# Softmax sums on four column groups, and their inverse written to both partition halves

**Profile.** One profiled execution on the slowest core, in us unless ns is written; L12 is line 12 of the kernel. 1 busy time (PEld: TensorE's weight loads), 2 busy tenths in 40 slices (PEclk: granted clock), 3 DMA queues, 4 the chain that ended last, 5 costly groups with the idle time before them and its releaser, 6 DMA issues.

```text
span 418.5 us, 9900 instructions
## 1 busy us (share of the span) xinstructions
PE 383.1 (92%) x3698; PEld 276.6 (66%) x3698; DVE 307.4 (73%) x924; ACT 237.4 (57%) x352; POOL 239.7 (57%) x338
## 2 busy tenths in 40 slices
PE   3789999999999999999999999799999999998821
PEld 1587677776777767777677777667876865544410
DVE  0667888778887788887887788784536636789896
ACT  2356655566566665576655665464321356787941
POOL 3368785566655666666656667375825422132775
PEclk9989999999999999999999999899999999999985
DMA  7112011010103100000000000000000000000001
GB/s 254 22 8 53 3 17 27 4 8 5 5 4 80 26 1 3 2 4 3 1 2 2 2 3 2 0 2 3 3 0 2 2 2 0 2 2 2 25 27 52
DMA packets 41568, 6.96 MB, mean 17 GB/s; under 512 B 38320, under 2 KB 40240, under 8 KB 41392
## 3 DMA queue, kind: packets, MB, share of 16 engines
q1 hardware_dynamic: 41520, 6.32, 9.4%
HBM read 5.12 MB, written 1.05 MB: 15 GB/s over the span
## 4 chain that ended last, share of the span: by engine, by line
PE 77%; DVE 11%; ACT 6%; issue 3%; DMA 1%; SPq 0%; POOLq 0%; POOL 0%; DVEq 0%; ACTq 0%
PE banks L178 14%; PE banks L152 14%; PE banks L220 10%; PE banks L704 7%; PE banks L197 5%; PE banks L136 4%; PE banks L158 4%; PE banks L171 4%; PE banks L748 3%; PE banks L761 3%; PE banks L169 2%; PE banks L727 2%; ACT probs L292 1%; DVE unused L358 1%; PE banks L684 1%
## 5 line engine op out<-in xcount | busy, mean ns | idle before, releaser
L292 ACT ACTIVATE probs<-banks 128x768 f32<-128x768 f32 (+1 forms) x96 | 84.9, 885 | 106.4 <-PE banks L158 106.4
L358 DVE CUSTOM_DVE_ANT_0 unused<-banks,neg_mask 128x512 bf16<-128x512 f32 (+3 forms) x256 | 112.6, 487 | 27.6 <-PE banks L136 26.2
L457 POOL TENSOR_SCALAR_AFFINE_SELECT probs<-probs 128x256 f32<-128x256 f32 x128 | 51.1, 412 | 104.7 <-ACT probs L292 101.4
L178 PE MATMUL banks<-probs,v_nat 128*64 128x256 f32 (+3 forms) x512 | 74.5, 433 | 0.0
L178 PEld LDWEIGHTS banks<-probs,v_nat 128*64 128x64 f32 x512 | 36.6, 137 | 45.3 <-issue 40.4
L903 POOL TENSOR_TENSOR rstd<-var_e,halves 128x4 f32<-128x4 f32 (+1 forms) x16 | 14.4, 898 | 60.1 <-DVE var_e L979 59.8
L152 PE MATMUL banks<-q_hi,k_hi 64*128 64x256 f32 (+3 forms) x256 | 44.1, 336 | 1.6 <-ACT probs L292 1.6
L367 DVE SCALAR_TENSOR_TENSOR q_lo<-banks,bias_qk,q_hi 128x512 fp32r<-128x512 f32 x32 | 24.0, 751 | 28.4 <-ACT q_hi L311 28.4
L158 PE MATMUL banks<-shift,ones_r 64*128 64x256 f32 (+3 forms) x256 | 41.9, 320 | 1.5 <-DMA shift<-neg_max 1.5
L152 PE MATMUL banks<-q_lo,k_hi 64*128 64x256 f32 (+3 forms) x256 | 42.2, 322 | 0.0
L152 PE MATMUL banks<-q_hi,k_lo 64*128 64x256 f32 (+3 forms) x256 | 42.1, 321 | 0.0
(11 more groups left out here) (125 smaller groups left out, 833.9 us busy)
## 6 DMA issues: line engine op xcount, KB each, us to landing
shift<-neg_max SPq DMA_DIRECT2D x256, 0.5 KB, 2.0
attn_t<-w_qkv SPq DMA_DIRECT2D x1, 1344.0 KB, 7.2
attn_t<-xT SPq DMA_DIRECT2D x4, 256.0 KB, 7.4
x_s<-x_nat SPq DMA_DIRECT2D x1, 1024.0 KB, 5.0
wo_s<-wo SPq DMA_DIRECT2D x1, 512.0 KB, 4.2
out<-y_out SPq DMA_DIRECT2D x2, 256.0 KB, 2.8
out<-y_out SPq DMA_DIRECT2D x4, 128.0 KB, 1.7
neg_mask<-causal SPq DMA_DIRECT2D x1, 256.0 KB, 4.0
```

Source lines behind the costliest of these rows:

```text
L178: last = mm(o_ps[HALF[h], j * T:S], v_nat[:, v // 2 % 2, j, v % 2, HALF[h]], p_of(v, j, h, 0, S - j * T), start=(j == 0), stop=(j == NT - 1))
L292: nc.scalar.activation(probs[:, v % 2, AT[j]:AT[j] + 2 * n].rearrange("p (h s) -> p h s", h=2), st[:, :, 0:n], ACT.Exp, scale=D ** -0.5).t ...
L358: last = V.tensor_tensor_reduce(out=unused[:, h, at:at + n], in0=mx[:, h, at:at + n], in1=neg_mask[:, S - n:S], scale=-1.0, scalar=3.0e38, ...
L457: return nc.gpsimd.affine_select(out=blk, in_=blk, compare_op=ALU.is_ge, fill=0.0, base=0, pattern=pattern + [[1, T]], channel_multiplier=-1)
```

**Old kernel.**

| what | value |
|---|---|
| time, median of 3 runs (lowest, highest) | 421.7 us (421.54, 421.75) |
| profiled execution: time, span | 420.25 us, 418.5 us |
| busy share of the span: PE, DVE, ACT, POOL | 92%, 73%, 57%, 57% |
| PE busy in 180 to 220 us, granted clock there | 39.89 of 40.00 us, 1.00 |
| chain of the end: PE, DVE, ACT | 77%, 11%, 6% |
| L169, first sums of two successive units on the chain | 189.25 us, 197.88 us |
| L367, low half of q of two successive units | 197.54 us, 206.14 us |
| L398, corrected inverse, mean of one (60 to 270 us) | 0.691 us |
| L328, L332, logarithm and exponential, mean of one | 0.597 us, 0.631 us |

**Task.**

```python
q = jnp.einsum('bse,hed->bhsd', x, Wq) + bq[None, :, None, :]
k = jnp.einsum('bse,hed->bhsd', x, Wk) + bk[None, :, None, :]
v = jnp.einsum('bse,hed->bhsd', x, Wv) + bv[None, :, None, :]
scores = jnp.einsum('bhsd,bhtd->bhst', q, k) / jnp.sqrt(jnp.float32(64))
scores = jnp.where(causal, scores, -jnp.inf)
attn = jax.nn.softmax(scores, axis=-1)
out = jnp.einsum('bhst,bhtd->bhsd', attn, v)
out = out.transpose(0, 2, 1, 3).reshape(B, 512, 16 * 64) @ Wo + bo
```

**Patch.** The sums go to four groups of 32 columns of the PE array instead of two of 64: two groups take query columns 0 to 255 and two take 256 to 511, so that `su` is 256 columns wide instead of 512. The logarithm, the exponential and the residual (`inverse`'s first operation, in place in the bank) are then 256 columns wide. The corrected inverse is written by four operations of 64 partitions and 256 columns, two of them from one half of the partitions to the other, because the weighted values still need 512 columns. In `weigh` each head's 64 columns become two groups of 32; the rows of `wo` and `b_v` are reordered to match on the host.

```diff
--- before.py
+++ after.py
@@ -11,6 +11,10 @@
 PAIRS = H // 2
 UNITS = PAIRS * B
 HALF = [slice(0, D), slice(D, 2 * D)]
+Q = D // 2
+
+
+QUARTER = [slice(Q * g, Q * (g + 1)) for g in range(4)]
 C = 77
 F = 128
 
@@ -57,8 +61,8 @@
         shift = sb("shift", [128, 2, S], f32r)
         probs = sb("probs", [128, 2, 2560])
         p_sum = sb("p_sum", [128, 2, 2, S - T])
-        ln_sum = sb("ln_sum", [128, S])
-        r_near = sb("r_near", [128, S])
+        ln_sum = sb("ln_sum", [128, S // 2])
+        r_near = sb("r_near", [128, S // 2])
         r_neg = sb("r_neg", [128, S])
         ones64 = sb("ones64", [128, D])
         ones_r = sb("ones_r", [128, 128], f32r)
@@ -69,7 +73,7 @@
         mx = banks[:, 2:4, :]
         aux = [banks[:, 4, :], banks[:, 5, :]]
         o_ps = banks[:, 6, :]
-        su = banks[:, 7, :]
+        su = banks[:, 7, 0:S // 2]
 
         x_in = [sem(f"x_in{b}") for b in range(B)]
         w_in, w_rest_in, const_in = sem("w_in"), sem("w_rest_in"), sem("const_in")
@@ -160,23 +164,29 @@
                 last.then_inc(st_done, 1)
 
             def sums(v):
+
                 pe.wait_ge(added, 4 * v + 4)
                 if has(v + 2):
                     pe.wait_ge(v_out, v + 3)
                 elif v:
                     pe.wait_ge(o_out, v)
                 for h in (0, 1):
-                    mm(su[HALF[h], 0:T], ones64[:, :], p_of(v, 0, h, 0, T), start=True, stop=True)
+                    mm(su[QUARTER[h], 0:T], ones64[:, 0:Q], p_of(v, 0, h, 0, T), start=True, stop=True)
                 for h in (0, 1):
-                    last = mm(su[HALF[h], T:S], ones64[:, :], p_sum[:, v % 2, h, :], start=True, stop=True)
+                    mm(su[QUARTER[2 + h], :], ones64[:, 0:Q], p_sum[:, v % 2, h, T:3 * T], start=True, stop=True)
+                for h in (0, 1):
+                    last = mm(su[QUARTER[h], T:2 * T], ones64[:, 0:Q], p_sum[:, v % 2, h, 0:T], start=True, stop=True)
                 last.then_inc(sum_done, 1)
 
             def weigh(v):
+
                 pe.wait_ge(masked, 3 * v + 3)
                 for j in range(NT):
-                    for h in (0, 1):
-                        last = mm(o_ps[HALF[h], j * T:S], v_nat[:, v // 2 % 2, j, v % 2, HALF[h]], p_of(v, j, h, 0, S - j * T),
-                                  start=(j == 0), stop=(j == NT - 1))
+                    for part in (0, 1):
+                        for h in (0, 1):
+                            last = mm(o_ps[QUARTER[2 * part + h], j * T:S],
+                                      v_nat[:, v // 2 % 2, j, v % 2, h * D + part * Q:h * D + (part + 1) * Q],
+                                      p_of(v, j, h, 0, S - j * T), start=(j == 0), stop=(j == NT - 1))
                 last.then_inc(o_done, 1)
 
             def values(v, part):
@@ -395,8 +405,12 @@
                 dve.wait_ge(err_out, v + 1)
                 if v:
                     dve.wait_ge(o_out, v)
-                V.scalar_tensor_tensor(out=r_neg[:, :], in0=su, scalar=2.0, in1=r_near[:, :],
-                                       op0=ALU.subtract, op1=ALU.mult).then_inc(neg_out, 1)
+                for rows in (0, 1):
+                    for n in (0, 1):
+                        last = V.scalar_tensor_tensor(
+                            out=r_neg[HALF[(n + rows) % 2], n * S // 2:(n + 1) * S // 2], in0=su[HALF[n], :], scalar=2.0,
+                            in1=r_near[HALF[n], :], op0=ALU.subtract, op1=ALU.mult)
+                last.then_inc(neg_out, 1)
 
             def normalise(v):
                 b, p = place(v)
@@ -1101,6 +1115,7 @@
 
     g = {k: np.asarray(v) for k, v in inputs.items()}
     pairs = lambda w: w.transpose(1, 0, 2).reshape(E, PAIRS, 2 * D).transpose(1, 0, 2)
+    quarters = lambda w: w.reshape(PAIRS, 2, 2, Q, -1).transpose(0, 2, 1, 3, 4).reshape(PAIRS, 2 * D, -1)
     x = g["x"]
     bf = g["L0_ffn_kernel"].dtype
     mask = np.zeros((T, S), np.float32)
@@ -1109,11 +1124,11 @@
         "xT": x.reshape(B * S, E).T,
         "w_qkv": np.stack([pairs(g["L0_attn_W" + n]) for n in "qkv"], 2).transpose(1, 0, 2, 3),
         "b_qk": np.stack([g["L0_attn_b" + n].reshape(PAIRS, 2 * D).T for n in "qk"], 1),
-        "b_v": g["L0_attn_bv"].reshape(PAIRS, 2 * D).T,
+        "b_v": quarters(g["L0_attn_bv"])[:, :, 0].T,
         "causal": mask,
         "ident": np.eye(128).astype(bf),
         "x_nat": x.reshape(B, NT, T, E).transpose(2, 0, 1, 3),
-        "wo": g["L0_attn_Wo"].reshape(PAIRS, 2 * D, E).transpose(1, 0, 2),
+        "wo": quarters(g["L0_attn_Wo"]).transpose(1, 0, 2),
         "b_o": np.broadcast_to(g["L0_attn_bo"], (128, E)),
         "ctx_t": g["ctx_1024"].transpose(2, 0, 1),
         "w_x": np.stack([g["L0_xattn_W" + n].T for n in "qkvo"], 1),
```

**Forecast.** TensorE and, just as tightly, a loop through VectorE were taken to bound the 8.6 us slot. Loop: -0.29 + 0.74 - 0.15 = +0.30 us, less slack about 0.15; over some 29 slots +4.4 us: 426 us, range 418 to 431.

**Effect.** The kernel now needs 1.9% more time.

The changed kernel takes 430.0 us (428.69 to 430.39, four runs) beside 421.73 us before: a ratio of 1.0186, 95% interval 1.0157 to 1.0214, so about 8 us slower.

What follows compares the result with a forecast made beforehand.

Steps and rivals of the forecast that it cites:

- TensorE would gain 0.43 us a slot: Attention sums on TensorE: with four column groups at once, from 0.91 us to about 0.48 before the weighting starts.
- the 8.2 forecast for TensorE alone: Attention slot if only TensorE bound it: about 8.2 us instead of 8.6, 13 us less in all.
- The weighting would not suffer: Weighting on TensorE: streams as many columns per group as before, so it stays near 2.3 us.
- VectorE's loop would grow past its slack: Loop through VectorE, TensorE and ScalarE: +0.30 us, less slack of about 0.15; TensorE waits and its gain is lost.
- The wait was forecast at the maxima: TensorE's second maxima step: TensorE would wait there for VectorE's first maxima of the next unit, losing its gain.
- The residual would shrink by 0.29 us: Residual on VectorE, the inverse's first operation: from 0.70 to about 0.41 us, -0.29 in the loop.
- the wait of 0.17 ahead of it would go: VectorE's wait for the inverse: 0.17 us would go as ScalarE's two operations shrink, entered as -0.15 in the loop.
- The four corrections would start 0.34 us apart: Corrections on VectorE: four of 256 columns, about 1.43 us together against 0.69 for one, +0.74 in the loop.
- The slack was 0.15 us: Between the first maxima's end and TensorE's use of them: at most 0.17 us by estimate, counted as 0.15 or so.
- +0.15 was forecast: Growth of the attention slot: loop change +0.30 us less slack of about 0.15, so from 8.6 to about 8.75 us.
- 4.4 were forecast: Whole kernel: the slot's growth over some 29 slots adds 4.4 us, giving 426 us.
- the 29 slots of the forecast: Number of attention slots, some 29, over which the forecast counted the slot's growth, for +4.4 us.

**Why the prediction was right in direction and short in size.**

The changed kernel took 430.0 us where 421.73 were measured before. The main cause is VectorE's four corrections: they stand on the loop that sets the slot and take 1.76 us from the first start to normalise, where the one correction took 0.73. With two of the four left out the kernel took 406.5 us, with one left out 417.8 us. A slot, the turn of one pair of heads in the pipeline, went from 8.60 to 8.90 us.

- *TensorE would gain 0.43 us a slot from the sums on four column groups.* Right: the sums went from 0.91 to 0.46 us. With two corrections left out, so that VectorE no longer binds, the slot was 8.15 us, close to the 8.2 forecast for TensorE alone.
- *The weighting would not suffer from twice as many matmuls.* Right: 2.33 us after, 2.32 before. With the changed weighting kept, and sums (still on four column groups), residual and correction 512 columns wide, the kernel took 420.4 us, beside 421.4 for the kernel before.
- *VectorE's loop would grow past its slack, and TensorE wait and lose its gain.* Right in kind. The loop runs from the low half of q through the maxima, the inverse and normalise to TensorE's second maxima step, and through the projections and ScalarE back to q. TensorE's busy time in 200 us of the steady part fell from 199.78 to 191.73 us, at a granted clock of 1.00 in both. The wait was forecast at the maxima; more of it lies earlier, at the first values, which wait for normalise (7.6 us of idle matmuls in 23 slots; 1.0 us at the maxima, where weight loads waited 6.2 us). Both waits hang on the same VectorE work.
- *The residual would shrink by 0.29 us, and the wait of 0.17 ahead of it would go, put at 0.15.* Right for the width, 0.27. The start came 0.26 earlier and not 0.15: with no wait for ScalarE left, the residual starts 0.09 us before the low half of k ahead of it ends (206.03 and 206.12).
- *The four corrections would start 0.34 us apart and cost 0.74 us more than the one.* This term failed: they start 0.435 us apart and cost 1.03 more. The 0.34 was read from the maxima of 256 columns, which all start at partition 0 and overlap by some 0.08 us. The corrections go from one half of the partitions to the other, and each begins only as the one ahead ends. With all four reading and writing the lower half, in the same number and size, they started 0.33 apart, the slot fell from 8.90 to 8.59 us and the time to 420.4 us. So of the 1.03 us, 0.72 are the price of four operations in place of one (1.45 us to normalise against 0.73), close to the forecast, and 0.31 are that of changing the half. The two corrections that stay within their half, one in each, with the others left out, did not overlap either (0.86 us for two), so no operation has to read one half and write the other for the loss.
- *The slack was 0.15 us.* Too small, which hid part of the first miss. The kernel before had 0.17 us at TensorE's second maxima step, and a further 0.13 between normalise and the first maxima, which had to wait for TensorE there and did not afterwards. Of this, 0.11 came back: TensorE's next values start 0.28 us after its second maxima step where it had to wait there, and 0.17 in the kernel before; with two corrections left out, where it does not wait, it was 0.18 again.

So the sum of the loop, -0.26 for the start of the residual, -0.27 for its width, +1.03 for the corrections, -0.31 of slack and +0.11 for the restart, is +0.30 us a slot, where +0.15 was forecast; 8.3 us in all, where 4.4 were forecast. That 430.0 us stayed within the range of 418 to 431 is partly luck, as the misses work against each other. With the miss in the corrections alone, 0.29 us, the slot would have grown by 0.44 us and the kernel, over the 29 slots of the forecast, to some 434 us (an estimate); an earlier residual and more slack took 0.27 of it back, and the restart cost 0.11 again.

The Trainium skill, on its page "VectorE: DVE Perf Modes", section "Two Vector instructions with no wait between them", gives a rule for this, as a model: an instruction whose input starts in another group of 32 partitions than the input last read from the same memory, or whose output starts in another group than the last output written there, is held until every earlier VectorE instruction has ended. The trace agrees: 0.435 us apart from half to half, 0.33 within one half. An input in another half is enough here: the second and third corrections write the same half and still start 0.44 apart. A change of the output's half alone was not tried.

**What to carry to other kernels.**

Before shortening the busiest engine's work, follow the loop of waits through the others, and price what the change adds there by rows of the same pattern of partitions, not only of the same size. Halving the partitions of a VectorE operation saved nothing here: a correction of 64 partitions by 256 columns took 0.42 us, as the residual of 128 by 256 did, so four such operations, which spread the result over both halves, took more than twice the time of the one of 128 by 512 (1.76 against 0.73 us to the next operation). The loop's slack was spread over two places, 0.17 and 0.13 us, and each has to be looked for by what its stage waits on.

**What the runs showed of the hardware.**

Back-to-back VectorE operations of 256 columns overlap by about 0.07 to 0.08 us when they keep to one half of the partitions (0.406 us long, 0.33 apart) and not at all when they change it (0.42 long, 0.435 apart). For the four corrections of a slot that is 0.31 us, and 9.6 us of the kernel (430.0 against 420.4). Four column groups of 32 columns in full precision (f32) ran side by side as forecast: thirty-two matmuls took 2.33 us, where sixteen of the same length on two groups of 64 had taken 2.32.
